# Expert tiles of a fused attention and mixture-of-experts layer: TensorE's tile program written out, and 63 + 15 tiles in place of 64 + 16

### Which function is being tuned?

```python
# 32 sequences of 128 tokens, 128 features; 16 heads of 64; 8 experts with 256 hidden features, top 2
x = x + tanh(g_xattn) * cross_attention(layernorm(x), ctx, ctx)
xt = layernorm(x).reshape(-1, 128)              # 4096 tokens
topk_vals, topk_idx = top_k(xt @ router_w.T, 2)
g = sigmoid(topk_vals); g = g / (g.sum(-1) + 1e-10)
for e in range(8):
    ge = where(topk_idx == e, g, 0).sum(-1)
    h = silu(xt @ w_gate[e]) * (xt @ w_up[e])
    out = out + ge[:, None] * (h @ w_down[e])
x = x + tanh(g_ffn) * out
```

### What was edited?

TensorE's expert stage becomes a straight program over 78 tiles. A word of experts is loaded once, after the gate and up products of a tile, two tiles (`SOON` = 2) before its first digit is used. A tile's digit is picked out where it is used, once for the gate and up products and once for the down product. Each of the two parts has one tile fewer (63 and 15), so word 8 begins at tile 63. ScalarE's and VectorE's loops stay loops, but the last group has six tiles (`ENDS`). Waits on finished scatters count `uses(r, tiles)`.

```diff
+TILES = [t - 1 for t in NT]
+N_TILES = sum(TILES)
+ENDS = N_TILES - RING * (TB - 1)
+
+def uses(r, tiles):
+    return (tiles - r + RING - 1) // RING
...
             for r in range(RING):
-                sp.wait_ge(y_scattered[r], 16 * TB)
+                sp.wait_ge(y_scattered[r], 16 * uses(r, N_TILES))
...
-            with pool.Fori(LATE_AT + 1, TB) as it:
+            with pool.Fori(LATE_AT + 1, TB - 1) as it:
                 scatter_results(it)
+            scatter_results(TB - 1, upto=ENDS)
...
-            def tiles_body(it, first=False, last=False, between=None):
-                words = load_values(packed[0:1, bass.ds(it, 2)], mybir.EngineType.PE, E ** RING - 1)
-                experts = [(words[w] >> (3 * r)) & (E - 1) for w in range(2) for r in range(RING)][RING - BEHIND:]
-                for r in range(RING):
-                    t = RING * it + r
-                    if between and r in between:
-                        between[r]()
-                    if not (last and r == RING - 1):
-                        turn(t + 1, r + 1, 16 * (it + (r + 1) // RING) + 16)
-                    gate_up(t, r, experts[BEHIND + r])
...
-                        down(t - 2, r - 2, experts[BEHIND + r - 2])
-                return experts
...
-            fill("LAST RK", 0, NUNIT - 1, LateFill(1), None)
-            with pe.Fori(3, NTB[0] - 1) as it:
-                tiles_body(it)
-            pe.wait_ge(plan, 2 * PLAN_STEPS)
-            for it in range(NTB[0] - 1, TB):
-                experts = tiles_body(it, last=it == TB - 1)
+            words = {}
+            def word_of(t):
+                n = 0 if t < TILES[0] else 1
+                return NTB[0] * n + (t - TILES[0] * n) // RING, (t - TILES[0] * n) % RING
+            def load_word(w):
+                words[w] = load_values(packed[0:1, 1 + w:2 + w], mybir.EngineType.PE, E ** RING - 1)[0]
+            def expert(t):
+                w, digit = word_of(t)
+                return (words[w] >> (3 * digit)) & (E - 1)
...
+            load_word(0)
+            turn(0)
+            for t in range(N_TILES):
+                if t in between:
+                    between[t]()
+                if t + 1 < N_TILES:
+                    turn(t + 1)
+                gate_up(t, expert(t))
+                ahead = word_of(t + SOON)[0] if t + SOON < N_TILES else 0
+                if ahead not in words:
+                    if ahead == NTB[0]:
+                        pe.wait_ge(plan, 2 * PLAN_STEPS)
+                    load_word(ahead)
+                if t == 1:
+                    pe.wait_ge(out_moved, B)
+                if t >= 1:
+                    turn_hidden(t - 1)
+                if t == 2:
+                    wait_moved(pe, [Fill(TAIL - 2), Fill(TAIL - 1)])
+                if t >= 2:
+                    down(t - 2, expert(t - 2))
+            turn_hidden(N_TILES - 1)
+            down(N_TILES - 2, expert(N_TILES - 2))
+            down(N_TILES - 1, expert(N_TILES - 1))
...
-                for r in range(RING):
+                for r in range(ENDS if last else RING):
                     t = RING * it + r
-                    if last and r >= RING - SOON:
-                        sum_group(r - (RING - SOON))
+                    if last and r >= ENDS - SOON:
+                        sum_group(r - (ENDS - SOON))
```

More of the change, by code:

```diff
@@ L288, in build @@
         places = sb("places", [P, RING], U32)
-        xt_late = v[:, :, :, :, :].rearrange("p u b o d -> p (u b o d)")[:, 0:NT[1] * ROW]\
+        xt_late = v[:, :, :, :, :].rearrange("p u b o d -> p (u b o d)")[:, 0:TILES[1] * ROW]\
             .rearrange("p (n w) -> p n w", w=ROW)
@@ L350, in build @@
         xt_loaded = [sem(f"xt_loaded{i}") for i in range(RING)]
-        late_loaded = [sem(f"late_loaded{i}") for i in range(NT[1])]
+        late_loaded = [sem(f"late_loaded{i}") for i in range(TILES[1])]
         xt_turned, xt_hi_ready, xt_ready = sem("xt_turned"), sem("xt_hi_ready"), sem("xt_ready")
@@ L461, in wait_sorted, with load_tiles @@
                 sp.wait_ge(spare_written, 16 * (n + 1))
-            def load_tiles(n, it, first=False, beside=None):
+            def load_tiles(n, it, first=False, beside=None, upto=RING):
                 starts = load_values(first_row[0:1, bass.ds(it * RING, RING)], mybir.EngineType.SP,
                                      E * REGION[n] + (SPARE - 1) * P)
-                for r in range(RING):
+                for r in range(upto):
                     if not first:
@@ L486, in _ @@
             load_tiles(0, LATE_AT + 1, beside=lambda r: write_pads(1, r, at))
-            with sp.Fori(LATE_AT + 2, NTB[0]) as it:
-                load_tiles(0, it)
+            for it in range(LATE_AT + 2, NTB[0]):
+                load_tiles(0, it, upto=min(RING, TILES[0] - RING * it))
             wait_sorted(1)
             starts = load_values(first_row[0:1, NT[0]:T], mybir.EngineType.SP, E * REGION[1] + (SPARE - 1) * P)
-            for i in range(NT[1]):
+            for i in range(TILES[1]):
                 sp.dma_start(xt_late[:, i, :], sorted_rows[1][bass.ds(starts[i], P), :]).then_inc(late_loaded[i], 16)
             for r in range(RING):
-                sp.wait_ge(y_scattered[r], 16 * TB)
+                sp.wait_ge(y_scattered[r], 16 * uses(r, N_TILES))
             for g in range(DONE, NG):
@@ L677, in _, with scatter_results @@
             pad_places(1)
-            def scatter_results(it):
-                for r in range(RING):
+            def scatter_results(it, upto=RING):
+                for r in range(upto):
                     wait_apart(pool, y_ready, RING * it + (r + 1))
@@ L863, in early_results @@
                     for r in range(RING):
-                        act.wait_ge(y_scattered[r], 16 * NTB[0])
+                        act.wait_ge(y_scattered[r], 16 * uses(r, TILES[0]))
                 if 0 <= g < DONE:
@@ L873, in tiles_body @@
                         between[r]()
-                    if not (last and r == RING - 1):
+                    if not (last and r == ENDS - 1):
                         high(t + 1, r + 1)
@@ L892, in _ @@
                 tiles_body(it, last=it == TB - 1, late=True)
-            move_hidden(T - 1, T - 1)
+            move_hidden(N_TILES - 1, N_TILES - 1)
             for g in range(NG):
@@ L1124, in _, with turn @@
             pe.wait_ge(oT_ready, NOCT)
[L1126 to L1130, removed]
+            def turn(t):
+                r = t % RING
+                late = t >= TILES[0]
+                pe.wait_ge(late_loaded[t - TILES[0]] if late else xt_loaded[r], 16 if late else 16 * (t // RING + 1))
+                if t > 0:
                     pe.wait_ge(xt_ready, t)
-                rows_in = xt_late[:, t - NT[0], 0:P] if late else xt[:, r % RING, 0:P]
+                rows_in = xt_late[:, t - TILES[0], 0:P] if late else xt[:, r, 0:P]
                 nc.tensor.transpose(xt_ps[:, 0:P], rows_in, ident[:, :]).then_inc(xt_turned, 1)
@@ L1136, in _, with gate_up @@
             wd_flat = wd[:, :, :, :].rearrange("p e c d -> p (e c d)")
-            def gate_up(t, r, e):
+            def gate_up(t, e):
+                r = t % RING
                 pe.wait_ge(xt_ready, t + 1)
-                if not (isinstance(t, int) and t < 2):
+                if t >= 2:
                     pe.wait_ge(hid_ready, t - 1)
@@ L1143, in gate_up, with turn_hidden @@
                         [w[:, bass.ds(e * (2 * F), 2 * F)] for w in wgu_flat]).then_inc(gu_done, 1)
-            def turn_hidden(t, r):
+            def turn_hidden(t):
+                r = t % RING
                 pe.wait_ge(hid_ready, t + 1)
-                if not (isinstance(t, int) and t < 2):
+                if t >= 2:
                     pe.wait_ge(hidT_ready, t - 1)
@@ L1151, in turn_hidden, with down @@
                 mm.then_inc(hid_turned, 1)
-            def down(t, r, e):
+            def down(t, e):
+                r = t % RING
                 pe.wait_ge(hidT_ready, t + 1)
-                if not (isinstance(t, int) and t < 2):
+                if t >= 2:
                     pe.wait_ge(y_ready, t - 1)
@@ L1192, in _ @@
-            pe.wait_ge(plan, 2 * PLAN_STEPS)
-            for it in range(NTB[0] - 1, TB):
-                experts = tiles_body(it, last=it == TB - 1)
-            turn_hidden(T - 1, T - 1)
-            down(T - 2, T - 2, experts[BEHIND + RING - 2])
-            down(T - 1, T - 1, experts[BEHIND + RING - 1])
+            words = {}
+            def word_of(t):
+                n = 0 if t < TILES[0] else 1
+                return NTB[0] * n + (t - TILES[0] * n) // RING, (t - TILES[0] * n) % RING
@@ new lines, in load_word @@
+            def load_word(w):
[3 more added lines that the diff above has]
+                return (words[w] >> (3 * digit)) & (E - 1)
+            between = {1: lambda: fill("X2", 0, STEPS - 2, late_x2, LAST),
+                       2: lambda: logits(B - 2, late_x2),
```

(11 more changed lines are left out.)

### Where does the old version spend its time?

The page is one execution under the profiler, slowest core; times in us unless marked ns, Lnnn a source line. Parts: engine busy times, 40 slices in busy tenths (PEclk is TensorE's granted clock), DMA queues, the critical chain, the costliest instruction groups (busy, mean ns, idle before and its releaser), DMA issues.

```text
span 583.8 us, 17874 instructions
## 1 busy us (share of the span) xinstructions
PE 545.2 (93%) x5099; PEld 495.8 (85%) x5100; DVE 431.8 (74%) x1369; ACT 435.0 (75%) x1630; POOL 315.7 (54%) x604
## 2 busy tenths in 40 slices
PE   2898999999999999999999999999889999999991
PEld 1787999999999999999999999998777877788870
DVE  3587788887778888778888778877756657656676
ACT  1587888898888989888898888988745665555550
POOL 4505834556464564646456464553555755557762
PEclk9999999999999999999999999999999999999996
DMA  7330001010010100001010020000032323254486
GB/s 222 108 109 2 20 1 30 7 33 29 9 32 6 36 9 27 27 9 36 5 32 26 10 68 6 18 9 11 15 85 60 97 74 84 81 147 106 119 280 198
DMA packets 41197, 33.31 MB, mean 57 GB/s; under 512 B 5304, under 2 KB 37184, under 8 KB 41152
## 3 DMA queue, kind: packets, MB, share of 16 engines
q1 hardware_dynamic: 30864, 17.43, 11.4%
q0 software_dynamic: 4608, 9.51, 4.9%
q10 hardware_dynamic: 5680, 5.84, 3.3%
HBM read 19.03 MB, written 13.73 MB: 56 GB/s over the span
## 4 chain that ended last, share of the span: by engine, by line
PE 88%; ACT 4%; DVE 3%; issue 2%; DMA 2%; POOL 0%; POOLq 0%; SPq 0%; ACTq 0%; DVEq 0%
PE m L1047 10%; PE sa L1017 10%; PE m L1033 10%; PE m L993 9%; PE pj L924 9%; PE pj L926 7%; PE pj L925 7%; PE pj L1158 6%; ACT p_buf L737 2%; PE sa L924 2%; PE sb L924 2%; PE m L1133 2%; PE sb L926 2%; PE sb L925 2%; PE sa L926 2%
## 5 line engine op out<-in xcount | busy, mean ns | idle before, releaser
L737 ACT ACTIVATE p_buf<-sa,neg_maxa 128x128 f32<-128x128 f32 x256 | 92.4, 377 | 31.1 <-DVE neg_maxa L1411 31.1
L683 POOL DMA_INDIRECT results<-p_buf,places x80 | 77.8, 973 | 42.0 <-issue 21.6
L737 ACT ACTIVATE p_buf<-sb,neg_maxb 128x128 f32<-128x128 f32 x256 | 93.7, 381 | 0.0
L610 POOL DMA_INDIRECT sorted_rows<-rows,slot x64 | 66.1, 1033 | 34.0 <-issue 17.7
L747 ACT COPY pT_buf<-m 128x512 f32<-128x512 f32 x128 | 77.2, 604 | 2.5 <-PE m L1033 2.0
L660 POOL TENSOR_TENSOR p_buf<-p_buf,rdenb 128x512 f32<-128x512 f32 x31 | 40.4, 1304 | 70.9 <-DVE rdenb L1418 70.8
L1033 PE MATMUL m<-ident,p_buf 128*128 128x128 f32 x512 | 77.8, 275 | 0.8 <-ACT pT_buf L747 0.8
L1017 PE MATMUL sa<-qkT 64*128 64x128 f32 x512 | 66.8, 279 | 0.8 <-ACT p_buf L737 0.7
L1017 PE MATMUL sb<-qkT 64*128 64x128 f32 x512 | 66.9, 279 | 0.0
L1306 DVE COPY qkT<-pj 128x512 f32<-128x512 f32 x64 | 44.1, 689 | 30.7 <-PE pj L926 30.7
L993 PEld LDWEIGHTS m<-woT,oT 128*128 128x128 f32 x512 | 61.9, 191 | 4.2 <-ACT oT L751 1.9
(11 more groups left out here) (201 smaller groups left out, 1564.8 us busy)
## 6 DMA issues: line engine op xcount, KB each, us to landing
xt<-sorted_rows SPq DMA_DIRECT2D x64, 65.0 KB, 1.9
qkT<-results ACTq DMA_DIRECT2D x7, 512.0 KB, 5.2
x_in<-in_x SPq DMA_DIRECT2D x16, 128.0 KB, 2.2
c_in<-in_ctx SPq DMA_DIRECT2D x16, 128.0 KB, 2.3
out<-qkT ACTq DMA_DIRECT2D x8, 256.0 KB, 2.6
results<-p_buf,places POOLq DMA_INDIRECT x80, 2.5
sorted_rows<-pad_rows SPq DMA_DIRECT2D x2, 520.0 KB
sorted_rows<-pad_rows SPq DMA_DIRECT2D x16, 65.0 KB
```

The costliest lines, as they stand in the source:

```text
L610: nc.gpsimd.indirect_dma_start(sorted_rows[n], bass.IndirectOffsetOnAxis(slot[:, us, b, k:k + 1], axis=0), rows[:, us * UB + b, k, :], Non ...
L683: nc.gpsimd.indirect_dma_start(results, bass.IndirectOffsetOnAxis(places[:, r:r + 1], axis=0), y[:, r, :], None)\
L737: op = nc.scalar.activation(p_buf[:, c, place, i * P:(i + 1) * P], s_ps[o][c][:, i * P:(i + 1) * P], ACT.Exp, bias=neg_max[c][:, o, i:i + ...
```

### What were the times without the change?

| what | value |
|---|---|
| time, median of 3 runs | 584.02 us |
| profiled execution: its time, its span | 585.68 us, 583.8 us |
| mean granted TensorE clock (share of full speed) | 0.989 |
| TensorE matmul busy | 545.2 us, 93% |
| TensorE share of the chain that ended last | 88% |
| VectorE, ScalarE, GpSimd busy | 74%, 75%, 54% |
| `L1158` (down product), x320 | 49.1 us |
| `L683` (GpSimd scatter of a result tile) x80 | 77.8 us, 973 ns each |

### What happened to the run time?

The edit saved 1.0% of the run time.

The changed kernel takes 578.78 us (median of 4 runs, 577.67 to 580.71) against 585.2 us for the kernel before in the same comparison (584.0 to 586.47): a ratio of 0.9896, 95% interval 0.9875 to 0.9918. The forecast was 575.5 us, with a range of 571.0 to 580.5 us.

A forecast was written before the change was run, and what follows sets the result against it. The prediction took TensorE to bound the expert stage: 2.95 us from two tiles plus 5.6 us from group boundaries make 8.5 us, so 584.0 - 8.5 = 575.5 us, range 571.0 to 580.5 us.

The forecast's parts named there:

- tile term: Expert stage on TensorE: taking out two tiles at the steady 1.476 us each saves 2.95 us.
- boundary term: Nine boundaries between groups of eight tiles hold 8.4 us at 0.93 us each; about two thirds, 5.6 us, comes back.
- the boundary that the forecast read as 0.26 us: Group boundary in TensorE's written-out part: transposes 1.74 us apart against 1.476 us, so it costs 0.26 us at once.
- some boundaries meet VectorE's planning work: A reason given for getting back only about two thirds of the boundaries' 8.4 us; no size of its own.
- a burst of picking digits: At each group boundary: the change takes the burst apart, picking digits one tile at a time; part of the 5.6 us.
- the load is hidden behind queued products: At group boundaries: the word is loaded behind queued gate and up products; part of the 5.6 us.
- The way to the other side: TensorE's picks show 0.2 us in each of 78 tiles, adding 15.6 us, about 591 us; chance of slower 0.06.

### Why was the prediction right, and where its terms were not?

**The outcome.** The kernel became 1.04% faster (585.2 to 578.8 us; ratio 0.9896, interval 0.9875 to 0.9918) from two about equal causes. With the two tiles fewer and TensorE's old program it took 581.5 us, 3.3 us less than before; with all 80 tiles and the new program it took 581.6 us, 3.0 us less. In the trace the two tiles are 3.00 us and the rest of the expert stage 3.76 us. The new program's share has two parts: it loads one word of experts at each start of a group of eight tiles where the old one loaded two, and it has no loop. The forecast of 575.5 us was 3.3 us too low; 1.2 us of that is the kernel before, taken at 584.0 and measured again at 585.2 us. Its tile term held; its boundary term was too large, and was given for the wrong reasons.

**The tiles.** The forecast took 2 x 1.476 = 2.95 us for two tiles, since tiles follow each other at TensorE's own rate where nothing interrupts. That held, to within what the runs resolve. A tile had no hidden partner that would keep the time: GpSimd, which scatters the results, was busy for 54% of the span before and after, and the tail behind the last tile's gate product stayed at 17.02 against 16.65 us.

**The boundaries, the step that was mis-sized.** The forecast priced each of nine group boundaries at 0.93 us, what one stretch of eight tiles took beyond 8 x 1.476 us, and expected two thirds of 8.4 us back, 5.6 us. The traces gave back 3.76 us. The stretch chosen, tiles 8 to 16, was a bad yardstick: it took 12.74 us before and 12.71 us after, although its own boundary fell from 1.98 to 1.66 us. Of its excess the boundary step was 0.50 us; the rest lay at other steps. The better price stood beside it in the same trace: the distance between the first gate matmuls on the two sides of a boundary. It was 0.39 to 0.92 us over 1.476 us at all but two of the nine (the two were 1.30 and 0.18 us). The transposes understate it: at the boundary that the forecast read as 0.26 us, the gate matmuls lay 2.04 us apart, 0.56 us over the steady rate. So part of what the forecast took to be lost behind the boundary was at the boundary itself.

**Why shorter boundaries don't all reach the end.** The nine boundary steps shrank by 4.26 us in sum, and 0.50 us of it was given back. At tile 8 nothing was left: the steps into tiles 8 and 9 took 3.42 us together before and 3.44 us after, since VectorE has other work in front of splitting tile 9's rows. From tile 32 to 40 the boundary shrank by 0.81 us and the group by only 0.44 us, because steps inside it grew (1.69 to 1.89, 2.38 to 2.50 and 1.73 to 1.85 us). VectorE does the planning for the second part there, ahead of the split rows that TensorE waits for. With that work put behind four tiles instead of three the step of 2.50 us fell to 2.09 us and a later one grew from 1.85 to 2.07 us. Into tile 24 nothing changed at all, 2.78 and 2.77 us. The forecast named this loss ("some boundaries meet VectorE's planning work") and took too little for it.

**What the boundary was made of.** The forecast said that a burst of picking digits is taken apart and that the load is hidden behind queued products. Neither was what paid. A burst of picks had next to nothing to give: at the five boundaries outside the loop the old program took 9.55 us in sum, and a written-out program with the same two-word load and its picks tile by tile took 9.43 us. Nor did the place of the load: with the one-word load moved back to the front of the group's first tile the kernel took 578.3 us, no slower than the changed kernel, and the last five group starts took 1.50 to 1.63 us a step. What costs is the second word and the loop. With two words per load again, and nothing else different, the kernel took 580.7 us, and eight boundaries together 14.78 instead of 12.67 us, 0.26 us each. The old loop adds 0.45, 0.52 and 0.66 us at the three steps where it loops back, seen in the traces of the old program and of the written-out one with the same two-word load; one of the two traces has a late DMA just ahead of the third. The loop's share is shown in the steps, not by the total times, whose intervals overlap. The forecast named neither cause. The rewrite happened to remove both, and that its saving still came near enough to keep the time in the range is in part luck.

The price of a word fits: with seven more words loaded in a row where TensorE's queue was empty, the first transpose came 1.59 us later, 0.23 us per word. The Trainium skill, "Runtime: NRT & Kernel Launch", section "Instruction fetch mechanics", puts the runtime's own register loads at about 200 ns per register even in bulk. The 0.23 us per word here, loaded by the kernel from SBUF, are close to that. The likely reading is that one word's load is nearly covered by the products that TensorE has queued, and that the second word's comes on top uncovered: 0.26 us at a boundary against 0.23 us with nothing to hide it.

**The way to the other side.** The forecast feared that picks in each tile would show, 0.2 us in each of 78. The steady rate was 1.476 us per tile before and 1.477 us after, so none showed.

**What is left open.** A load behind a product is not always hidden. From tile 46 to 47 and 54 to 55 the changed kernel took 1.72 and 1.70 us, and 1.49 and 1.47 us without a load there; yet the same kind of load ahead of tile 63 cost nothing. Why was not tried. Nor was the loop's cost taken apart into its branch, its register arithmetic and the computed address of its load.

### What carries over to other kernels?

Price a boundary by its own step in the timeline and not by the excess of the whole stretch, and look first at which other engine's work lies in each stretch: where VectorE sets the pace, a shorter gap on TensorE is given back. When an engine's program loads registers, load no value twice: here the re-read word cost 0.26 us per group start, and where the one needed word was loaded hardly mattered. Work rounded up to whole groups is worth trimming when each piece costs its full steady time, 1.48 us per tile here.

### What did the runs show of the hardware that was not expected?

A load of one word into TensorE's registers took 0.23 us with nothing to hide it. Right in front of a transpose, while earlier matmuls were still queued, 0.02 to 0.15 us of it showed at each of the last five group starts.

A turn of the old program's loop, eight tiles long, cost TensorE 0.45 to 0.66 us beyond the same boundary written out, its register arithmetic for the waits included. The Trainium skill, "Advanced Engine Details and Errata", section "Control Flow Timing", gives about 108 ns for a compare-and-branch. The measurement is of more than the branch alone, and it is the larger number that such a loop costs here.

A stretch of 3.5 us in which TensorE was busy for 1.29 us, as the one made by eight loads in a row ahead of the first tile, was followed by 2.5 us at a granted clock of 0.53, with the first gate matmul at 0.66 instead of 0.49 us.
